# The adapter layer at the head of a four-layer kernel: products moved into the opening, a transpose moved by a step, row pairs for the adapter

### What is the reference?

```python
# L0: adapter and layer norm (A = 64)
h = relu(x @ W1[lang] + b1[lang])
a = x + h @ W2[lang] + b2[lang]
x = x + (a - mean(a)) * rsqrt(var(a) + 1e-5) * gamma[lang] + beta[lang]
# L1: an expert and a shared gated FFN (256 -> 1024 -> 256), mixed by a gate
e = (gelu_tanh(x @ Wi0[t]) * (x @ Wi1[t])) @ Wo[t]
s = (gelu_tanh(x @ sWi0) * (x @ sWi1)) @ sWo
w = softmax(relu(concat(e[:, 0], s[:, 0]) @ g0) @ g1)
x = x + e * w[0] + s * w[1]
# L2: one linear layer by subject;  L3: an FFN (256 -> 1024 -> 256), last 64 outputs by subject
x = x + x @ W[subj].T + b[subj]
h3 = gelu(x @ W1 + b1)
x = x + concat(h3 @ W2 + b2, h3 @ We[subj] + be[subj])
```

### Which lines change?

- Chunk 2's `l0_hidden` goes from step 1 of layer 1 into the opening, behind `l0_turn(0)`; the first two tiles of chunk 1's second product go between the transposes of `l0_turn(0)`. Most of the products of zeros in the opening leave.
- Chunk 2 and 3's second product has 64 rows instead of 65. Token halves lie in the two halves of the partitions (`h0_pair`, W2 stored twice), and successive products alternate between the two halves. b2 is added to the token-major x by GpSimd (`add_b2`), between its splits of weight pieces.
- Chunk 3's `l0_hidden`, second product and statistics come one step earlier; its transposes go from the last step of chunk 0's layer 1 to behind `l1_up` of the first step of chunk 1's.
- Beta of chunk 0 is added by ScalarE instead of GpSimd. Chunk 0's x is issued ahead of the ids; the loads of the second sequence's adapter weights and of chunk 2 move ahead of a weight piece and of chunk 1's token-major x. The adapter table is wider, and each sequence loads the part it needs.

```diff
+L0_W2, L0_W1 = 0, D
+L0_GAMMA, L0_BETA, L0_B1 = L0_W1 + KB * A, L0_W1 + KB * A + KB, L0_W1 + KB * A + 2 * KB
+L0_W2_TWICE, L0_B2 = L0_B1 + 1, L0_B1 + 1 + D
+L0_COLS = L0_B2 + D
+L0_PART = [slice(0, L0_B1 + 1), slice(L0_W1, L0_COLS)]
...
-            h0 = sb0("h0", [A + 1, NC, T])
+            h0 = sb0("h0", [A + 1, CPB, T])
+            h0_pair = sb0("h0_pair", [P, CPB, TPB * P])
...
-        l0_h_ps = [ps[:, n, 0:TPB * P] for n in (0, 4, 4, 5)]
+        l0_h_ps = [ps[:, n, 0:TPB * P] for n in (0, 4, 6, 5)]
         l0_first = [ps[:, n, 0:D] for n in (2, 3, 6, 7)]
-        l0_a_ps = [ps[:, n:n + KB, :] for n in (2, 6, 6, 4)]
+        l0_a_ps = [[ps[:, n], ps[:, m]] for n, m in ((2, 3), (5, 4), (6, 7), (4, 5))]
...
-                sp.dma_start(l0c[:, b], l0_c[bass.ds(lid, 1)].rearrange("e p n -> (e p) n")).then_inc(l0_landed[b], 16)
+                sp.dma_start(l0c[:, b, L0_PART[b]], l0_c[bass.ds(lid, 1), :, L0_PART[b]].rearrange("e p n -> (e p) n")).then_inc(l0_landed[b], 16)
...
@@ -238,10 +243,10 @@
             tid = [read_id(TYP, l1_e.shape[0])]
             load_first(0)
             load_first(1)
-            load_x_tok(1)
-            load_first(2)
             load_l0(1, read_id(LANG + 1, l0_c.shape[0]))
             load_x(2)
+            load_first(2)
+            load_x_tok(1)
             load_first(3)
             load_x_tok(2)
             tid.append(read_id(TYP + 1, l1_e.shape[0]))
...
@@ -286,9 +291,16 @@
                 pool.wait_ge(piece_hi, n_hi + 1)
                 return pool.tensor_tensor(lo, src, hi.bitcast(F32), ALU.subtract)
 
-            def lower_halves(q0, lo, hi):
-
-                with pool.Fori(0, NF // SLOTS) as t:
+            def add_b2(c):
+
+                pool.wait_ge(xt_landed[c], 16)
+                pool.wait_ge(l0_landed[1], 16)
+                pool.tensor_tensor(z[:, c], z[:, c], l0c[:, 1:2, L0_B2:L0_B2 + D].to_broadcast([P, NT, D]),
+                                   ALU.add).then_inc(l0_b2, 1)
+
+            def lower_halves(q0, lo, hi, first=0, n=NF):
+
+                with pool.Fori(first // SLOTS, n // SLOTS) as t:
                     for u in range(SLOTS):
                         pool.wait_ge(hi_act, SLOTS * t + (q0 + u + 1))
                         at = bass.ds(SLOTS * t + u, 1)
...
@@ -335,12 +347,10 @@
             pool.affine_select(out=ident[:], in_=ident[:], compare_op=ALU.not_equal, fill=1.0, base=0,
                                pattern=[[-1, P]], channel_multiplier=1).then_inc(ident_ready, 1)
 
-            pool.wait_ge(l0_h, 1)
-            pool.wait_ge(first_x, 1)
-            for k in range(KB):
-                pool.tensor_scalar(xs[:, 0, k], xs[:, 0, k], l0c[:, 0, L0_BETA + k:L0_BETA + k + 1], None,
-                                   ALU.add).then_inc(first_beta, 1)
-            lower_halves(Q_E0, el, eh)
+            lower_halves(Q_E0, el, eh, n=SLOTS)
+            add_b2(2)
+            lower_halves(Q_E0, el, eh, first=SLOTS)
+            add_b2(3)
             lower_halves(Q_S, sl, sh)
             pool.wait_ge(zero_ready, 1)
             n = 0
...
@@ -381,7 +391,7 @@
                 pe.wait_ge(x_landed[c], 16)
                 pe.wait_ge(l0_landed[b], 16)
                 if c == 2:
-                    pe.wait_ge(l0_relu, KB * 2)
+                    pe.wait_ge(l0_norm, NT)
                 if c == 3:
                     pe.wait_ge(l0_x1, KB * 3)
                 for k in range(KB):
...
@@ -413,17 +423,26 @@
                               start=False, stop=True).then_inc(first_a, 1)
 
             def l0_adapted(c, tiles=range(NT)):
-                if c == 2:
-                    pe.wait_ge(l0_z, KB)
                 for n in tiles:
-                    pe.wait_ge(l0_relu, KB * c + n // TPB + 1)
-                    mm = pe.matmul(l0_a_ps[c].rearrange("p k (h d) -> p (k h) d", d=D)[:, n],
+                    pe.wait_ge(l0_relu, KB * c + (KB if c == 2 else n // TPB + 1))
+                    mm = pe.matmul(l0_a_ps[c][n // TPB][:, n % TPB * D:(n % TPB + 1) * D],
                                    h0[:, c, n * P:(n + 1) * P], l0c[0:A + 1, c // CPB, L0_W2:L0_W2 + D],
                                    start=True, stop=True)
                     if n % TPB == TPB - 1:
                         mm.then_inc(l0_a, 1)
 
-            def l0_turn(c):
+            def l0_adapted_pair(c):
+
+                pe.wait_ge(l0_relu, KB * (c + 1))
+                for n in (0, TPB, 1, TPB + 1):
+                    half, m = n // TPB, n % TPB
+                    mm = pe.matmul(l0_a_ps[c][half][:, m * D:(m + 1) * D],
+                                   h0_pair[half * A:(half + 1) * A, c - CPB, m * P:(m + 1) * P],
+                                   l0c[half * A:(half + 1) * A, 1, L0_W2_TWICE:L0_W2_TWICE + D], start=True, stop=True)
+                    if m == TPB - 1:
+                        mm.then_inc(l0_a, 1)
+
+            def l0_turn(c, between=()):
                 if c == 1:
                     pe.wait_ge(l0_z, KB * 2)
                 if c == 2:
...
@@ -434,12 +453,12 @@
                         mm = pe.transpose(l0_t_ps[c][:, k, n * P:(n + 1) * P], z[:, c, n, k * P:(k + 1) * P], ident[:])
                         if n == NT - 1:
                             mm.then_inc(l0_t, 1)
-                    if c == 0:
-                        keep_busy(1, A)
-
-
-            WOVEN = {0: [(l0_adapted, 1, range(TPB, NT))], 1: [(l0_hidden, 2)], 3: [(l0_adapted, 2)], NF - 1: [(l0_turn, 1)],
-                     NF + 2: [(l0_turn, 2)], NF + 4: [(l0_hidden, 3)], NF + 5: [(l0_adapted, 3)], S1 - 1: [(l0_turn, 3)]}
+                    if n in between:
+                        l0_adapted(1, [n])
+
+
+            WOVEN = {0: [(l0_adapted, 1, range(TPB, NT))], 3: [(l0_adapted_pair, 2)], NF - 1: [(l0_turn, 1)],
+                     NF + 2: [(l0_turn, 2)], NF + 3: [(l0_hidden, 3)], NF + 4: [(l0_adapted_pair, 3)]}
 
 
             pe.wait_ge(warm_ready, 1)
...
@@ -453,9 +472,8 @@
             first_adapted()
             l0_hidden(1)
             keep_busy(2)
-            l0_turn(0)
-            l0_adapted(1, range(TPB))
-            keep_busy(2)
+            l0_turn(0, between=range(TPB))
+            l0_hidden(2)
 
             def first_up():
 
...
@@ -503,7 +521,7 @@
                 wh, wl = (eh, el) if s < NF else (sh, sl)
                 acc, j = (acc_a, s) if s < NF else (acc_b, s - NF)
                 if is_chunk(i, 0) and s == 0:
-                    pe.wait_ge(l0_relu, KB * 3)
+                    pe.wait_ge(l0_z, KB)
                 if is_chunk(i, 0) and s == NF:
                     pe.wait_ge(l0_x1, KB * 2)
                 if is_chunk(i, 1) and s == 0:
...
@@ -596,6 +614,8 @@
                         pe.wait_ge(l1_mul, S1 + GATE_STEP)
                         gate_out(0)
                     l1_up(1, s, 0)
+                    if s == 0:
+                        l0_turn(3)
                     if s < LAG:
                         l1_dn(0, S1 - LAG + s)
                     else:
...
@@ -642,8 +662,15 @@
                     act.activation(h0[0:A, c, h * TPB * P:(h + 1) * TPB * P], l0_h_ps[c][h * A:(h + 1) * A], ACT.Relu,
                                    bias=l0c[h * A:(h + 1) * A, c // CPB, L0_B1:L0_B1 + 1]).then_inc(l0_relu, 1)
 
+            def l0_relu_pair(c):
+                act.wait_ge(l0_h, c + 1)
+                act.activation(h0_pair[:, c - CPB], l0_h_ps[c], ACT.Relu,
+                               bias=l0c[:, 1, L0_B1:L0_B1 + 1]).then_inc(l0_relu, KB)
+
             def l0_add_beta(c):
                 act.wait_ge(l0_h, c + 1)
+                if c == 0:
+                    act.wait_ge(first_x, 1)
                 for k in range(KB):
                     last = act.activation(xs[:, c, k], xs[:, c, k], ACT.Identity,
                                           bias=l0c[:, c // CPB, L0_BETA + k:L0_BETA + k + 1])
...
+            act.dma_start(xs[:, 0], x[0]).then_inc(x_landed[0], 16)
             act.dma_start(ids_s[:], ids[:]).then_inc(ids_landed, 16)
-            act.dma_start(xs[:, 0], x[0]).then_inc(x_landed[0], 16)
             act.wait_ge(eps_ready, 1)
             act.activation(scrap[:], eps[:], ACT.Sqrt)
             l0_relu_c(0)
+            l0_add_beta(0)
             first_deviation(0)
             first_deviation(1)
+            l0_relu_c(1, [0])
             upper_half(0)
-            l0_relu_c(1, [0])
             upper_half(1)
             for k in range(KB):
...
 
-            WOVEN = {0: [(upper_half, 3), (l0_add_beta, 1)], 1: [(l0_relu_c, 2), (upper_half, 4)],
+            WOVEN = {0: [(upper_half, 3), (l0_add_beta, 1)], 1: [(upper_half, 4), (l0_relu_pair, 2)],
                      2: [(upper_half, 5), (l0_add_beta, 2)], 3: [(upper_half, 6)], 4: [(upper_half, 7)],
                      5: [(upper_half, Q_S)], 6: [(l0_deviation, 1), (l0_deviation, 2), (upper_half, Q_S + 1)],
-                     NF + 4: [(upper_half, Q_S + 7), (l0_relu_c, 3), (l0_add_beta, 3)], S1 - 1: [(l0_deviation, 3)]}
```

(33 more changed lines are left out.)

### What did one profiled run look like?

One profiled execution on the slowest core, in us unless ns is written; L12 is line 12 of the kernel. 1 busy time (PEld: TensorE's weight loads), 2 busy tenths in 40 slices (PEclk: granted clock), 3 DMA queues, 4 the chain that ended last, 5 costly groups with the idle time before them and its releaser, 6 DMA issues.

```text
span 394.8 us, 5072 instructions
## 1 busy us (share of the span) xinstructions
PE 387.4 (98%) x1744; PEld 317.9 (81%) x1744; DVE 201.6 (51%) x320; ACT 173.9 (44%) x260; POOL 106.5 (27%) x78
## 2 busy tenths in 40 slices
PE   8999999988999999999999999999999999999996
PEld 6778888767878888888888888888888888888885
DVE  2764685264776675565533323576533332366522
ACT  2775646533245333554322333564522343465542
POOL 1744344730991699902000000500200000000000
PEclk9999999999999999999999999999999999999999
DMA  7865222100242123000100000000100000000101
GB/s 226 319 191 172 83 80 90 48 23 0 72 130 81 40 81 95 1 0 2 53 0 2 0 0 2 0 3 0 53 0 0 0 0 0 0 0 0 53 2 53
DMA packets 10453, 19.27 MB, mean 49 GB/s; under 512 B 3778, under 2 KB 5058, under 8 KB 10434
## 3 DMA queue, kind: packets, MB, share of 16 engines
q1 hardware_dynamic: 10288, 18.50, 14.6%
q10 hardware_dynamic: 146, 0.52, 0.4%
HBM read 16.92 MB, written 2.10 MB: 48 GB/s over the span
## 4 chain that ended last, share of the span: by engine, by line
PE 96%; DVE 2%; ACT 1%; issue 1%; DVEq 0%
PE ps L375 30%; PE ps L377 30%; PE ps L376 29%; PE ps L420 1%; PE ps L389 1%; PE ps L434 1%; PE ps L447 1%; DVE z L788 1%; PE ps L402 1%; PE ps L396 0%; PE ps L412 0%; DVE hid L838 0%; ACT L654 0%; ACT hh L702 0%; PE ps L556 0%
## 5 line engine op out<-in xcount | busy, mean ns | idle before, releaser
L838 DVE TENSOR_TENSOR hid<-ps,hid 128x512 f32<-128x512 f32 x64 | 44.2, 690 | 96.2 <-PE ps L377 84.4
L702 ACT ACTIVATE hh<-hid 128x512 fp32r<-128x512 f32 x64 | 40.4, 632 | 98.5 <-DVE hid L838 98.5
L846 DVE TENSOR_TENSOR hl<-hid,hh 128x512 fp32r<-128x512 f32 x64 | 56.2, 879 | 35.2 <-ACT hh L702 34.6
L698 ACT ACTIVATE hid<-ps 128x512 f32<-128x512 f32 x64 | 38.2, 596 | 57.8 <-PE ps L377 57.7
L938 DVE TENSOR_TENSOR hl<-hid,hh 128x512 fp32r<-128x512 f32 x32 | 23.4, 730 | 35.4 <-ACT hh L732 35.4
L375 PE MATMUL ps<-x1h,eh 128*128 128x512 f32 x96 | 37.6, 392 | 0.0
L377 PE MATMUL ps<-x1l,eh 128*128 128x512 f32 x96 | 37.4, 390 | 0.0
L376 PE MATMUL ps<-x1h,el 128*128 128x512 f32 x96 | 37.4, 389 | 0.0
L375 PE MATMUL ps<-x1h,sh 128*128 128x512 f32 x96 | 37.3, 389 | 0.0
L376 PE MATMUL ps<-x1h,sl 128*128 128x512 f32 x96 | 37.3, 389 | 0.0
L377 PE MATMUL ps<-x1l,sh 128*128 128x512 f32 x96 | 37.3, 389 | 0.0
(11 more groups left out here) (135 smaller groups left out, 761.9 us busy)
## 6 DMA issues: line engine op xcount, KB each, us to landing
raw<-l_e SPq DMA_DIRECT2D x16, 384.0 KB, 3.1
raw<-l_s SPq DMA_DIRECT2D x8, 384.0 KB, 3.1
out<-xs SPq DMA_DIRECT2D x8, 256.0 KB, 2.1
raw<-l_w SPq DMA_DIRECT2D x8, 224.0 KB, 2.4
xs<-x SPq DMA_DIRECT2D x3, 512.0 KB, 4.9
z<-x_tok SPq DMA_DIRECT2D x3, 512.0 KB, 6.5
xs<-x ACTq DMA_DIRECT2D x1, 512.0 KB, 3.3
g0s<-g SPq DMA_DIRECT2D x1, 512.0 KB, 6.0
```

The source lines that it names most:

```text
L698: act.activation(hid[:, s % 2], up[s % 2][:, 0], ACT.Gelu_apprx_tanh).then_inc(l1_gelu, 1)
L702: act.activation(hh[:, slot(i, s)], hid[:, s % 2], ACT.Copy).then_inc(l1_hi, 1)
L838: dve.tensor_tensor(hid[:, s % 2], up[s % 2][:, 1], hid[:, s % 2], ALU.mult).then_inc(l1_mul, 1)
L846: dve.tensor_tensor(hl[:, slot(i, s)], hid[:, s % 2], hh[:, slot(i, s)].bitcast(F32), ALU.subtract).then_inc(l1_split, 1)
```

### How fast was the old version?

| | |
|---|---|
| time, median of 3 runs | 397.6 us (397.08 to 397.9) |
| profiled execution | 396.58 us, span 394.8 us |
| busy share of the span | TensorE 98%, VectorE 51%, ScalarE 44%, GpSimd 27% |
| TensorE on the chain that ended last | 96% of the span |
| granted TensorE clock over the span | 1.00 of full speed |
| load of one chunk of x by the sync queue, median from issue to landing | 4.9 us |

### What was predicted before the run?

The prediction took TensorE to bound the kernel, busy for 98% of the span. Its terms, 1.0 + 1.7 + 1.4 = 4.1 us, took 397.6 to about 393.5 us, range 392.0 to 395.4 us.

### What happened to the run time?

Faster: a run takes 1.6% less time than it did.

The changed kernel takes 391.32 us (390.99 to 391.38), the kernel before beside it 397.69 us (397.08 to 397.9): 6.4 us less, a ratio of 0.9841 with a 95% interval of 0.9823 to 0.9858. The profiled execution took 391.3 us with a span of 389.5 us.

The account below looks back on a forecast made before the run.

Parts of the forecast that it names:

- The opening takes its new products for nothing: Opening, before the first real product at 15.61 us: moved products replace filler, so the opening's length was counted as unchanged.
- Chunk 2's first product off the later stream: Step 1 of layer 1, behind the opening: chunk 2's first product is removed there, 1.02 us off.
- Row pairs: Adapter products of chunks 2 and 3: half-height products overlap, half of 1.73 us goes, twice: 1.7 us.
- The wait for the normalisation: Chunk 3's transposes, waiting 2.43 us for VectorE: moved a step earlier, 1 us of wait stays, 1.4 us won.
- The b2 additions on GpSimd cost nothing: GpSimd's additions of b2: they fall between pieces that it has time for.
- The feared late landing of chunk 2's x: Opening loads: x lands near 20 us, first product 5 us late, about 398.5 us; slower by over 0.2%: 0.04.

### Why the prediction missed: right way, too small

The main cause of the measured 6.4 us is the place of chunk 3's transposes: they went from the end of chunk 0's last step, where TensorE waited 2.43 us for VectorE's normalisation, to behind twelve products of chunk 1. With this move made alone in the kernel before, the time was 393.38 us against 397.55, 4.17 us of gain. The prediction gave 393.5 us, 392.0 to 395.4; the time was 391.32 us, below the range.

- **The opening takes its new products for nothing: right.** The first real product started at 15.02 to 15.46 us in four traces with the changed opening, at 15.10 to 15.61 us in four with the one before. The filler that left had covered a wait for VectorE and ScalarE, and 0.56 us of waiting remained.
- **Chunk 2's first product off the later stream, 1.0 us: right, a little small.** Its 1.02 us went, and with it the slow product behind it, 0.43 instead of 0.23 us: 1.2 us, read from the traces.
- **Row pairs, 1.7 us: the size was wrong.** The eight entries fell from 1.73 to 1.06 us, not to half, and the next full product rose from 0.24 to 0.43 us. That is 0.48 us a chunk, 1.0 us for both. The reason given, neighbours in different halves overlap, was not supported either: with the products issued half by half they took 1.07 us all the same.
- **The wait for the normalisation, 1.4 us of 2.43 won: this step failed.** It counted 1.4 us for the moved transposes, and the move alone brought 4.17. Two errors were in the wait itself. I kept 1 us of it; none was left ahead of chunk 3's transposes, as twelve products (2.7 us) lie ahead of the transposes and the normalisation began before they ended. And I gave part of the credit to the earlier statistics: with those put back by a step the kernel took 391.17 us, no slower, while with the transposes put back it waited 2.58 us and took 395.12 us.
- **The largest part of the error: the wait was priced at its own length.** In a second execution of the kernel before, the same 2.43 us of idle time was followed by a granted clock of 0.66 on average from 90 to 95 us, with seven products of 0.41 to 0.43 us instead of 0.23 (the rate of 1.2 instead of 2.4 GHz). Of 34 timed executions of this kernel 27 had a lowered mean clock and took 397.35 us or more; the seven at full clock took 396.88 us or less. The trace that the prediction read was one in which the clock stayed at 1.00. It took 396.58 us, below every timed run then known; the gap to the median of 397.6 us was a hint that something in the usual execution was not in that trace. What shows the cause is the kernel before with ten products of zeros in the wait: 396.26 us against 397.55, 1.29 us less, clock at 1.00.
- **The b2 additions on GpSimd cost nothing: right.** They take 2.00 us each, and no product waited for GpSimd.

The terms as measured: 4.2 us for the moved transposes (2.43 of wait, 1.29 of clock, 0.45 that no run takes apart), 1.2 us for the moved product, 1.0 us for the pairs: 6.4 us. The first comes from a run with this part alone, the other two only from the traces. The 0.7 us that the pairs were rated too high hid part of the 2.8 us that the transposes were rated too low. The feared late landing of chunk 2's x did come near: in two of the four traces with the changed opening TensorE waited 0.28 and 0.93 us for it, and the first real product still started at 15.02 and 15.43 us, within the spread of the others.

The Trainium skill, "TensorE: Matmul & The Clock Gate", section "HAM oscillation — how this bites in real kernels", says that a wait between bursts of products can throttle the engine again, so that the next burst starts cold. The trace agrees for the 2.43 us wait, in one profiled execution of two and, by the mean clock, in 27 timed executions of 34; with TensorE kept busy in that place it did not happen in seven.

### What carries over to other kernels?

When TensorE waits in mid-stream, price the wait and what the clock does behind it, and put real work of the next stage ahead of the waiting instruction before you try to make its producer faster. Compare the profiled execution's time with the median of the timed runs first; if they differ by more than the term you argue about, that trace may lack it.

### What did the runs show of the hardware that was not expected?

- The same kernel with the same wait of 2.43 us kept full clock in one profiled execution and lost it in another, which cost about 1.6 us there; filling the wait with products of zeros narrowed the times from 396.55 to 397.89 us down to 396.13 to 396.7 us.
- Products of 64 rows by 256 columns took 1.06 us for eight entries where those of 65 rows took 1.73 us, in both orders that were tried, alternating between the halves and half by half. What makes them shorter was not settled.
- On the chain, whose ends are modelled for TensorE, the first full product behind a group with half the rows or half the columns took 0.43 us, instead of 0.23 to 0.24; behind the group of 65 rows it took 0.24, behind the transposes 0.23. The Trainium skill, "TensorEngine Tiling (Array Packing)", section "Tiling Modes", says that a change of the tiling mode drains the engine. The trace agrees: about 0.2 us for each return to full products.
